# Conditioning and adapter tiles spread over three head groups each, handed over through device memory

### Which function is being tuned?

```python
# x: (2, 2048, 512), 16 heads of 32
h = x @ W_cond[cat] + b_cond[cat]                     # per batch
q, k, v = split(h @ w_qkv.T)
s = q @ k.T / sqrt(32) - |i - j| * slope[head]; s = where(j > i, -1e4, s)
p = 0.5 * (1 + s * rsqrt(1 + s * s)); p = p / (sum(p) + 1e-6)
x = x + (p @ v) @ w_out.T
r = x + relu(x @ W1[lang] + b1) @ W2[lang] + b2       # adapter
z = layernorm(r) * gamma + beta
x = x + int8_matmul(quantize(z, scale=max|z| / 127 over both batches), weight_int8) * scales + bias
```

### What was edited?

The conditioning of batch 1 is placed in the groups 1, 2 and 3 of batch 0 (6, 6 and 4 tiles); the 12 early tiles go through a staging buffer to `h_d` in device memory and are loaded into `hT` chunk by chunk when the last group of batch 0 has finished with it. What follows attention for batch 0 is placed in the groups 0, 1 and 2 of batch 1 (5, 6 and 5 tiles); the attention output is kept in `o_d` and loaded tile by tile. `opening`'s and `ending`'s work stays. The slack, the scheduler's extra TensorE units for each pair, is 0.5 for the conditioning groups (0.7 in `closing` before) and 0.7 for the others (1.5 in `joining` before). Steps of one tile are at the least one pair apart, the normalized tile's transpose two, as before.

```diff
-    closing = Group(NC, [job for j in range(KB)
-                         for job in cond_jobs(j, 2 if j < TT else first[j // TT] + 1, first[NC] - 24 + j)], True, slack=0.7)
-    def joined(j):
-        c, i = j // TT, j % TT
-        over = first[c + 1] + LAG - 2
-        return after_jobs(j, 1 if c < NC - 1 else LAG + 10, min(over - 3 if i < 2 else over, first[NC] - 1),
-                          min(over - 1 if i < 2 else over + 8, first[NC] - 1))
-    joining = Group(NC, [job for j in range(KB) for job in joined(j)], True, slack=1.5)
+    def made_early(tiles, until):
+        return [job for j in tiles for job in cond_jobs(j, 4, until)]
+    spare_a = Group(NC, made_early(range(0, 6), PAIRS - 4), True, slack=0.5)
+    spare_b = Group(NC, made_early(range(6, 12), PAIRS - 4), True, slack=0.5)
+    closing = Group(NC, made_early(range(12, KB), first[3] - 1), True, slack=0.5)
+    def done_late(tiles, start):
+        return [job for j in tiles for job in after_jobs(j, start, PAIRS - 4, PAIRS - 2)]
+    joining = Group(NC, done_late(range(0, 5), 8), True, slack=0.7)
+    late_a = Group(NC, done_late(range(5, 11), 1), True, slack=0.7)
+    late_b = Group(NC, done_late(range(11, KB), 1), True, slack=0.7)
...
-        return ([(0, opening if b == 0 else joining)] + [(hg, plain) for hg in range(1, NG - 1)] +
-                [(NG - 1, ending if b == B - 1 else closing)])
+        return list(enumerate((opening, spare_a, spare_b, closing) if b == 0 else (joining, late_a, late_b, ending)))
...
+            def load_made(c):
+                chunk = slice(c * CH, (c + 1) * CH)
+                sp.dma_start(hT[:, :, chunk], h_d[:, :, chunk]).then_inc(s_hl, 16)
+            def keep_outputs(c):
+                sp.wait_ge(s_norm, (NG - 1) * NC + c + 1)
+                chunk = slice(c * CH, (c + 1) * CH)
+                sp.dma_start(o_d[:, :, chunk], oT[:, :, chunk]).then_inc(s_ost, 16)
+            def load_outputs(j):
+                sp.wait_ge(s_ost, 16 * max(3, j // TT + 1))
+                sp.dma_start(otl[:, j % 2], o_d[:, :, j * P:(j + 1) * P]).then_inc(s_otl[j % 2], 16)
...
+                    elif what == "h" and g is not opening:
+                        sp.wait_ge(s_evac, dve_base + rank)
+                        sp.dma_start(h_d[:, :, c * P:(c + 1) * P], hst[:, c % 2]).then_inc(s_hst[c % 2], 16)
...
+                            if g is closing and e[1].name == ("q", 0, "next"):
+                                pe.wait_ge(s_hl, 32)
+                            elif g is joining and e[1].name in (("q", 2), ("q", 3)):
+                                pe.wait_ge(s_hl, 16 * (e[1].name[1] + 1))
...
+                if G == NG:
+                    dve.wait_ge(s_ost, 16 * (c + 1))
                 dve.tensor_copy(out_slice(hg, c), ov[:, :])
```

More of the change, by code:

```diff
@@ L75, in cond_jobs, with after_jobs @@
     return [xt, Job(("h", j), [0.86] * 4, (xt,), start, end)]
-def after_jobs(j, start=0, end=0, late=0):
+def after_jobs(j, start=0, end=0, late=0, evac=EVAC, normed=NORMED):
     o = Job(("o", j), [0.86] * 4, (), start, end)
-    rt = Job(("rt", j), [0.45], (o,), start, late)
+    rt = Job(("rt", j), [0.45], (o,), start, late, evac)
     b2 = Job(("b2", j), [], (rt,), start, late, 0)
-    a = Job(("a", j), [0.86], (rt,), start, late)
-    w2 = Job(("w2", j), [0.86], (a, b2), start, late)
+    a = Job(("a", j), [0.86], (rt,), start, late, evac)
+    w2 = Job(("w2", j), [0.86], (a, b2), start, late, evac)
     norm = Job(("norm", j), [], (w2,), start, late, 0)
-    zt = Job(("zt", j), [0.45], (norm,), start, late, NORMED)
+    zt = Job(("zt", j), [0.45], (norm,), start, late, normed)
     return [o, rt, b2, a, w2, norm, zt]
@@ L135, in __init__ @@
         self.has_next = has_next
-        made, chunks = {}, {job.name[1] // TT for job in others if job.name[0] == "h"}
+        made = {}
         for job in others:
-            if job.name[0] == "h":
-                made.setdefault((job.name[1] // TT, 0 in chunks), []).append(job)
+            if job.name[0] == "h" and opens:
+                made.setdefault(job.name[1] // TT, []).append(job)
         f, end = self.first, len(self.pairs) - 1
@@ L153, in __init__ @@
         for name, start, until in wanted:
-            after = made.get((name[1], len(name) == 3), []) + ([staged] if name[0] != "v" and staged else [])
+            after = (made.get(name[1], []) if len(name) == 2 else []) + ([staged] if name[0] != "v" and staged else [])
             projections.append(Job(name, [0.86] * 4, after, start, until, EVAC if name[0] == "v" or not staged else STAGED))
@@ L221, in adaln_attn_ffn @@
     first = plain.first + [len(plain.pairs)]
+    UNITS, PAIRS = len(plain.units), len(plain.pairs)
     opening = Group(NC, [job for j in range(TT, KB)
                          for job in cond_jobs(j, first[j // TT - 1], first[j // TT] - (12 if j >= 2 * TT else 5))], True, True, 1.5)
-    closing = Group(NC, [job for j in range(KB)
-                         for job in cond_jobs(j, 2 if j < TT else first[j // TT] + 1, first[NC] - 24 + j)], True, slack=0.7)
-    def joined(j):
-        c, i = j // TT, j % TT
-        over = first[c + 1] + LAG - 2
-        return after_jobs(j, 1 if c < NC - 1 else LAG + 10, min(over - 3 if i < 2 else over, first[NC] - 1),
-                          min(over - 1 if i < 2 else over + 8, first[NC] - 1))
-    joining = Group(NC, [job for j in range(KB) for job in joined(j)], True, slack=1.5)
-    assert all(job.at <= first[job.name[1] // TT + 1] + LAG - 2 for job in joining.items if job.name[0] == "o")
+    def made_early(tiles, until):
[8 more added lines that the diff above has]
+    late_b = Group(NC, done_late(range(11, KB), 1), True, slack=0.7)
+    LATE = (joining, late_a, late_b)
     DONE = KB - TT - 2
     ending = Group(NC, [job for j in range(DONE) for job in
-                        after_jobs(j, first[j // TT + 1] + LAG + NORM, first[NC] - 9 + j - KB + TT, first[NC] - 1)], False, slack=1.0)
-    UNITS, PAIRS = len(plain.units), len(plain.pairs)
+                        after_jobs(j, first[j // TT + 1] + LAG + NORM, first[NC] - 9 + j - KB + TT, first[NC] - 1, 1, 2)], False, slack=1.0)
     TOTAL = B * NG * PAIRS
@@ L250, in runs, with batch_of @@
     def runs(b):
-        return ([(0, opening if b == 0 else joining)] + [(hg, plain) for hg in range(1, NG - 1)] +
-                [(NG - 1, ending if b == B - 1 else closing)])
+        return list(enumerate((opening, spare_a, spare_b, closing) if b == 0 else (joining, late_a, late_b, ending)))
+    def batch_of(g, name):
+        return (0 if g is opening else 1) if name[0] in ("xt", "h") else (1 if g is ending else 0)
     starts, n = {}, (PRO, PRO, 0)
@@ L334, in adaln_attn_ffn @@
         z_d = nc.dram_tensor("z_d", [P, KC, T], F32, kind="Internal").ap()
+        h_d = nc.dram_tensor("h_d", [P, KC, T], F32, kind="Internal").ap()
+        o_d = nc.dram_tensor("o_d", [P, NG, T], F32, kind="Internal").ap()
         x1_d = nc.dram_tensor("x1_d", [P, NG, T], F32, kind="Internal").ap()
@@ L350, in adaln_attn_ffn @@
         s_wt = sem("s_wt")
+        s_hst = [sem(f"s_hst_{i}") for i in range(2)]
+        s_hl = sem("s_hl")
+        s_ost = sem("s_ost")
+        s_otl = [sem(f"s_otl_{i}") for i in range(2)]
         s_item = sem("s_item")
@@ L399, in adaln_attn_ffn @@
         hid = hid.rearrange("p (t n) -> p t n", t=2)
+        hst = area[:, 8 * C:10 * C].rearrange("p (t k n) -> p t k n", t=2, k=KC)
+        otl = oT[:, NG - 1, 0:2 * C].rearrange("p (t k n) -> p t k n", t=2, k=NG)
         ring_y = yb[:, :, :].rearrange("p a n -> p (a n)")
@@ L458, in zs_before @@
         def zs_before(b, j):
-            order = [job.name[1] for job in (ending if b == B - 1 else joining).items if job.name[0] == "zt"]
+            order = [job.name[1] for g in ((ending,) if b == B - 1 else LATE) for job in g.items if job.name[0] == "zt"]
             n = KB * b
@@ L555, in after @@
                 if what == "o":
+                    if b == 0 and j + 2 < KB:
+                        sp.wait_ge(s_item, i + 1)
+                        load_outputs(j + 2)
                     sp.wait_ge(s_evac, done)
@@ L578, in group @@
                         load_res(d, j)
+                    if g is joining:
+                        for j in range(2):
+                            load_outputs(j)
+                if g is spare_a:
+                    sp.wait_ge(s_evac, dve_base)
+                    cond_weights(1, cids[1])
+                    for j in range(2):
+                        load_x(1, j)
                 if g is closing:
                     sp.wait_ge(s_evac, dve_base)
-                    cond_weights(b + 1, cids[b + 1])
-                    for j in range(2):
-                        load_x(b + 1, j)
+                    for a in range(2):
+                        sp.wait_ge(s_hst[a], 16 * 6)
+                    for c in range(2):
+                        load_made(c)
+                    made_at = max(g.item("v", 3), g.item("h", KB - 1))
```

(46 more changed lines are left out.)

### What did one profiled run look like?

How to read it: one execution, slowest core, us unless ns; L and a number is a source line. 1 busy time by engine, 2 the same in 40 slices (tenths; PEclk the granted TensorE clock), 3 DMA queues, 4 the chain that set the end, 5 groups by cost and what they waited for, 6 DMA issues and landing times.

```text
span 2189.8 us, 29394 instructions
## 1 busy us (share of the span) xinstructions
PE 1778.5 (81%) x10699; PEld 901.2 (41%) x10702; DVE 1736.8 (79%) x1730; ACT 1709.5 (78%) x1842; POOL 1693.0 (77%) x723
## 2 busy tenths in 40 slices
PE   5678888888887879997786887888888788988764
PEld 4455434333333445654343443433333344444231
DVE  4248888988999878977555777899999898879748
ACT  0037999999999978977554777999999998889652
POOL 3037899999989968877554776899998998889648
PEclk9899999999999989999988999999999999999889
DMA  5411111111111112212211212011111113112146
GB/s 182 150 50 41 46 31 31 42 38 35 36 35 45 31 56 64 60 41 61 68 44 47 81 50 64 24 44 40 36 32 36 41 31 90 42 57 58 59 160 204
DMA packets 122139, 130.38 MB, mean 60 GB/s; under 512 B 27372, under 2 KB 77548, under 8 KB 121580
## 3 DMA queue, kind: packets, MB, share of 16 engines
q1 hardware_dynamic: 121996, 128.51, 21.0%
HBM read 45.89 MB, written 22.54 MB: 31 GB/s over the span
## 4 chain that ended last, share of the span: by engine, by line
PE 34%; ACT 28%; DVE 17%; issue 11%; POOL 4%; SPq 3%; DMA 2%; DVEq 0%; POOLq 0%; ACTq 0%
ACT yb L765 11%; ACT gb L730 8%; ACT yb L767 8%; DVE gb L1094 6%; PE sc L943 6%; PE ov L921 6%; DVE gb L1159 5%; PE dn L921 5%; PE it L859 4%; PE it L866 4%; PE it L839 3%; SPq L479 3%; POOL oT L724 2%; PE it L843 2%; DMA area<-in_x_dram 1%
## 5 line engine op out<-in xcount | busy, mean ns | idle before, releaser
L691 POOL TENSOR_TENSOR yb<-yb 128x1024 f32<-128x1024 f32 x544 | 1503.6, 2776 | 384.8 <-DVE gb L1159 369.0
L1159 DVE TENSOR_TENSOR gb<-sc,yb 128x1024 f32<-128x1024 f32 x544 | 663.3, 1219 | 170.2 <-ACT yb L767 165.6
L765 ACT ACTIVATE yb<-sc 128x1024 f32<-128x1024 f32 x544 | 550.7, 1012 | 265.0 <-PE sc L943 157.9
L1094 DVE TENSOR_TENSOR gb<-gb,yb 128x1024 f32<-128x1024 f32 x544 | 753.8, 1386 | 0.0
L943 PE MATMUL sc<-qmv,kst 128*128 128x512 f32 (+3 forms) x1280 | 479.7, 458 | 175.0 <-DVE gb L1159 160.7
L767 ACT ACTIVATE yb<-yb 128x1024 f32<-128x1024 f32 x544 | 575.6, 1058 | 17.2
L730 ACT ACTIVATE gb<-gb 128x1024 f32<-128x1024 f32 x544 | 566.2, 1041 | 0.0
L943 PEld LDWEIGHTS sc<-qmv,kst 128*128 128x128 f32 x1280 | 230.6, 202 | 492.9 <-DVE gb L1159 342.8
L921 PE MATMUL ov<-gb,vv 128*32 128x512 f32 (+3 forms) x2560 | 320.0, 584 | 30.2 <-DVE den L1108 22.6
L921 PE MATMUL dn<-gb,ones 128*32 128x512 f32 (+3 forms) x2560 | 310.5, 568 | 0.0
L839 PE MATMUL it<-hT,wT 128*128 128x512 f32 x496 | 249.4, 608 | 14.4 <-ACT area L742 8.5
(11 more groups left out here) (118 smaller groups left out, 1087.9 us busy)
## 6 DMA issues: line engine op xcount, KB each, us to landing
qmv<-stage SPq DMA_DIRECT2D x384, 64.0 KB
kst<-stage SPq DMA_DIRECT2D x384, 64.0 KB
area<-in_x_dram SPq DMA_DIRECT2D x58, 256.0 KB, 2.8
out_dram<-oT SPq DMA_DIRECT2D x32, 256.0 KB, 3.2
wT<-wT_d SPq DMA_DIRECT2D x7, 768.0 KB, 4.3
x_d<-area SPq DMA_DIRECT2D x16, 256.0 KB, 2.6
z_d<-area SPq DMA_DIRECT2D x16, 256.0 KB, 2.9
gb<-z_d SPq DMA_DIRECT2D x4, 1024.0 KB, 12.2
```

The lines of the kernel that those rows point to most:

```text
L691: pool.tensor_tensor(y, y, y, ALU.mult).then_inc(s_y2, 1)
L765: act.activation(yview(n), sc[:, n % SLOTS], ACT.Square).then_inc(s_s2, 1)
L1094: dve.tensor_tensor(gview(n), gview(n), yview(n), ALU.add).then_inc(s_num, 1)
L1159: dve.tensor_tensor(gview(n), sc[:, n % SLOTS], yview(n), ALU.mult).then_inc(s_g, 1)
```

### How fast was the old version?

| | |
|---|---|
| median of 3 runs | 2194.39 us |
| profiled execution, its own time | 2191.51 us |
| its span | 2189.8 us |
| busy share of the span: PE, DVE, ACT, POOL | 81%, 79%, 78%, 77% |
| mean granted TensorE clock | 0.929 |
| DMA, mean | 60 GB/s |
| first, fifth group start (their first weight loads or projections) | 67, 1038 us |
| last group starts, last pair ends | 1823, 2066 us |

### What was expected?

ScalarE's three passes pace plain groups (208 us each), TensorE and hand-overs the crowded ones. From 2194 us, 88 for adapter tiles plus 20 for conditioning less about 4 for reload waits, 104 in all, gives 2090 us, 2050 to 2145 in 8 of 10 cases.

### Faster or slower?

New time over old: 0.9514, so faster.

The changed kernel takes 2084.97 us (median of 4 runs, 2082.66 to 2087.26) beside 2192.78 us for the kernel before: a ratio of 0.9514, 95% interval 0.9496 to 0.9533, 107.8 us less. The span of the profiled execution is 2080.9 us.

What follows compares the result with a forecast made beforehand.

Steps and rivals of the forecast that it cites:

- Adapter tiles, 88 us forecast: First three groups of batch 1: 232 us each, 697 for three, instead of 785 before, a gain of 88 us.
- 13 of ScalarE's own work: New adapter groups with 5 or 6 tiles: ScalarE's work for the tiles adds 13 us a group above plain.
- 11 of stalls: New adapter groups: stalls add 11 us a group above plain, besides ScalarE's own work.
- the group with 10 tiles: `ending`, taken as the moderately filled group: 10 tiles in 243 us, 35 above plain, 24 of them ScalarE's own work.
- ScalarE's 2.4 us a tile: ScalarE's own work for each adapter tile, read from `ending`: 2.4 us a tile, 24 us for 10 tiles.
- TensorE's idle time in plain groups: Plain groups of 208 us: TensorE idle about 36 us in each, into which the change moves the crowded work.
- Hand-over from step to step: Crowded groups: with TensorE it sets the pace; all conditioning costs 44 us above plain, all 16 adapter tiles 151.
- the way in which it could fail: Every group: steps one pair apart stall TensorE, 9.4 us a tile anywhere; 2210 us; slower by over 0.5% had chance 0.06.
- Conditioning, 20 us forecast: Groups of batch 0 taking conditioning tiles: 645 us instead of 413 + 252 = 665, a gain of 20 us.
- The 7 us a group above plain: Conditioning groups: tiles packed early and densely keep part of the crowding, taken as 7 us a group above plain.
- Waits at the reloads, 4 us forecast: At the batch change, waits for the reloads take back about 4 us of the gain.

### Why was the prediction right, and where a step of it was wrong?

The forecast was 2090 us, 104 us less than before, as 88 for the adapter tiles, 20 for the conditioning and 4 given back. The kernel took 2085.0 us, 107.8 us less.

Of the eight groups, 4 to 6 are the first three of batch 1. They hold the adapter tiles of batch 0 after the change; before it group 4 held all 16. A plain group, without such extra work, takes 208 to 211 us. A part is a quarter of a projection or of a tile's output product.

**The main cause.** The work of the adapter tiles no longer crowds the pairs. The three groups concerned fell from 785.7 to 702.4 us. With the tiles in the same three groups but packed more densely, they took 748.5 us, so how densely the work stands between the pairs is worth 46 us by itself. The other 38 us were there already with 14 tiles in one group and two in the next (747.9 us), with the attention output in memory, a later start and no deadlines; no run parts these. The traces show where the time goes. All engines run fixed lists, and in the old group with all 16 tiles VectorE stood 89.6 us in front of a tile's product or residual that was not there yet, with the next pair's work behind it. After the change it stands 4.6 us. Over all kernels run, the time of the three groups goes up and down with that wait, and also with TensorE's busy time for the same matmuls, which a lower clock stretches:

| kernel | groups 4 to 6, us | above the change | VectorE's wait for tiles, us | above the change | TensorE busy, above the change |
|---|---|---|---|---|---|
| the change | 702.4 | | 4.6 | | (611.0 us) |
| conditioning half put back | 704.0 | 1.6 | 4.6 | 0.0 | 2.6 |
| stores made twice | 705.9 | 3.5 | 5.7 | 1.1 | 5.1 |
| steps two pairs apart | 724.4 | 22.0 | 15.5 | 10.9 | 11.3 |
| fourteen tiles in one group | 747.9 | 45.5 | 48.4 | 43.8 | 13.8 |
| three groups, tiles packed densely | 748.5 | 46.1 | 53.3 | 48.7 | 21.8 |
| kernel before | 785.7 | 83.3 | 89.6 | 85.0 | 24.6 |
| kernel before, steps two pairs apart | 808.5 | 106.1 | 103.5 | 98.9 | 35.4 |

(Lengths by the first squaring of each group; the waits are the trace's, on the lines that empty a tile's output and adapter products.) That the wait itself is the cause was not isolated by a run of its own: the packing moved wait, clock and time together. Nor does the wait measure the loss one for one, as in a part of it the next pair would not have been ready either.

**Adapter tiles, 88 us forecast.** Right: 83.3 us by the groups, and 83.5 us with this half alone. The price of a spread group, plain 208 plus 13 of ScalarE's own work plus 11 of stalls, was taken from the group with 10 tiles. Measured were 231.0, 239.1 and 232.3 us, a sum of 702.4 for a forecast of 697 (three times 232 is 696). ScalarE's 2.4 us a tile held. The 11 us of stalls came without a reason why they should be the same in the new groups, and they depend on the packing, which the forecast did not price for these tiles: packed densely the same groups took 748.5 us, over 50 above the forecast. To that extent the hit is luck.

**Why it gains.** The forecast said that TensorE's idle time in plain groups takes up the work. That is half of it: spreading pays because each pair can then carry less, and only if the schedule makes use of that. With the same tiles in the same three groups, but up to three parts of a product behind a pair instead of two, the kernel took 2130.0 us, as slow as with fourteen tiles in one group (2128.4 us). In group 5 of the changed kernel an empty pair takes 2.95 us from its first squaring to the next one's, and one with two parts of a product behind it mostly 2.95 to 3.6 us; in the dense kernel's group 5 several with three parts took 4.2 to 7.1 us, while others with three kept 2.9 to 3.3. A group with fourteen tiles cannot be packed as loosely as the change: it has 129.6 of the scheduler's units for its 68 pairs, 1.9 a pair, and the change's slack of 0.7 gives 1.6.

**Hand-over from step to step.** The forecast named it beside TensorE's load as what paces a crowded group, and the way in which it could fail was that steps one pair apart stall TensorE wherever the tiles stand. They don't: the cost per tile above a plain group of 209 us fell from 9.9 us (158 us over 16 tiles) to 4.7 us (75 us over 16), of which 2.4 are ScalarE's. And more distance does not help: two pairs instead of one made the changed kernel slower by 21 us. The old one got slower by 20, but there other hand-overs moved closer together. In the changed kernel half of those 21 us are seen in VectorE's waits, 10.1 of them for residuals that came late, where there had been none; the rest is open.

**TensorE's clock.** The forecast did not price it. The old crowded group ran at a mean granted clock of 0.90, a fifth of its 367 us (73 us) at the 1.2 GHz level; groups 4 to 6 together ran at 0.92 before (16% of 786 us, about 126 us at that level) and 0.95 after (10% of 702 us, about 70 us). In one long stop of the old group TensorE was idle 2.66 and then 3.87 us within 8 us; the matmuls after the first gap still ran at full speed, and after the second the same two took 2.04 us in place of 1.10. The Trainium skill (TensorE: Matmul & The Clock Gate, HAM oscillation) says that idle gaps in TensorE's work drop it to its lower clock; these rows agree. The clock is thus part of what the stops cost and part of what the change gives back; its share of the 83 us was not measured by a run. An estimate bounds what it adds directly: for the same matmuls of the three groups TensorE was busy 635.6 us before and 611.0 after, so longer matmuls account for 25 us at most, and the other 59 us are TensorE's idle time.

**Conditioning, 20 us forecast.** Right: 25.2 us by the groups, 22 us by a run with this half put back. The 7 us a group above plain were assumed, and read from no row. The spread groups took 214 us where 215 was forecast, 5.6 above plain.

**Waits at the reloads, 4 us forecast.** This step was too dear: the group at the batch change, which does the reloads, took 214.3 us, as its two neighbours that do none (213.9 and 214.2).

### What carries over to other kernels?

Where engines run fixed lists, look first at the wait of the engine that must empty the background work, before the busy share of the engine that computes it: one late operand there holds up the main pipeline. Spread such work until each slot of the main loop has room for it, and then pack it loosely. In this kernel spreading over three groups with the dense packing took as long as fourteen tiles in one group, and one number in the schedule (slack 0.7 against 1.5) decided 45 us.

Look also at where the operand loads of the background work stand in the issuing queue. The Trainium skill (DMA: Bandwidth & Descriptors, Rules for kernel authors) advises to issue a DMA early and to wait for it late. The densely packed kernel shows what happens otherwise: a residual load that stood behind twelve operand transfers was issued 8.9 us after the first of them, and VectorE stood idle 9.34 us until it had landed.

### What did the runs show of the hardware that was not expected?

- Short stops cost twice: after TensorE had stood idle 3.87 us, eight matmuls of 128 x 128 took 1.92 us that took 1.05 us elsewhere in the same group, at a granted clock of 0.50.
- The 1 MB transfers that the change adds between on-chip and device memory took 7.0 to 7.1 us from issue to landing. The change moves 16.8 MB more (147.17 instead of 130.38 MB); with its stores doubled, another 8.4 MB, groups 1 to 3 kept their 642 us.
- Issuing takes SyncE time that a small load can stand behind: twelve operand transfers took it 8.31 us, 0.7 us each.
